# A two-phase transformer block in one kernel: wide clears moved into the attention steps, the split of the row maxima moved from VectorE to GpSimd, and its transposes to other slots

## The chip, the cores and the metric

The kernel runs on one core of a Trainium2 chip. The metric is the device time in microseconds of one execution. The engines are TensorE (PE; PEld is its weight load), VectorE (DVE), ScalarE (ACT), GpSimd (POOL) and SyncE (SP, which only issues DMA transfers here). Each runs its own instruction stream in order and waits for others by semaphores.

## What is computed

Images and text of 16 batch items become 708 tokens of 64 features each (196 patches, 512 text tokens). Then a first attention (linear, with normalised squares) and a second block (causal attention with experts, gate, small feed-forward with two norms) are each added to the tokens. Cut to what matters here:

```python
h = concatenate([patches(x) @ W + b, txt], axis=1)              # 16 x 708 x 64
h = h + attn(layernorm(h))                                      # first phase
# second phase, per batch item; 4 heads n, 4 experts e, d = 16
sx = einsum('bsh,ndh->bnsd', x, hl_w) + hl_b
q, k, v = einsum(sx, wq), einsum(sx, wk), einsum(sx, wv)
scores = einsum('bnesd,bntd->bnest', q, k) * d ** 0.5 + causal
att = softmax(scores, axis=-1)                                  # needs each row's maximum
qkv = where(pad, 0, einsum('bnest,bntd->bnesd', att, v))
gs = softmax(out @ gate_w + gate_b)
hn = layernorm(sum(qkv * gs) + resid)                           # norm "y"
hx = layernorm(fc2(relu(fc1(fx))) + fx)                         # norm "z"
h = h + fout * softmax(fout @ fgate_w.T)
```

## The kernel before

**Two phases.** The first phase works on pairs of batch items in steps -2 to 8 (`attention_step` on PE and the like on the other engines): patch matmuls, a layer norm (row sum L1054, centring L1057, square, root, `XN` on POOL at L613), the first attention, and the sum into `H`. Before the first step DVE makes the weights (`attention_weights`, L1002: a column mean L1007, its scaling L1009, the centred weights, the bias BVO at L1024). POOL adds that bias at L617 and the attention's result at L624.

**Slots.** The second phase runs iterations -2 to 16, each written out as 88 slots (4 heads of 22 units). Iteration `it` does four things at once for different batch items: scores, exponentials and weighted sums of item `it` (`C`), the row maxima of item `it + 1` (`M`), the input side of item `it + 2` (`A`: norm, transposes, projections, their three bf16 parts, DMA into `QA` and `KA`), and the output side of item `it - 1` (`D1`: gate, norms, feed-forward, output). Iteration -2 is woven into the steps of the first phase. Each slot has one unit of scores (PE L1153, two banks) with its exponentials (ACT L643) and one unit of maxima scores (PE L1168 and the mask L1171, three banks) with its reduction (DVE L824). Other work is pinned to slots by constants such as `PROJ_AT`, `FC1_AT`, `MAX0_AT`. POOL masks the exponentials (L506) ahead of the weighted sums on PE (L1191).

**The maxima.** The scores for the exponentials get the negated row maximum by three extra rows of the key and query operands, as three bf16 parts whose sum is the float32 maximum. Per half of the heads DVE joins `NM` and `NP` (L833), and then makes the parts in four small operations (L837 cast, L840 rest, L843 cast, L846 rest), one a slot, at slots 44 to 48 and 0 to 4. PE transposes the parts at slot `MAX0_AT` = 56 (half 0) and `MAX1_AT` = 11 (half 1) (`turn_maxima`, L1215), ACT copies them to `NT` (L657), and SP moves them into the last three rows of `QA` (L454, `max_in`). The scores need half 0 at slot 0 and half 1 at slot 44.

**The side bank.** All small matmuls share PSUM bank 7. `side_bank(name, count)` makes PE wait until the previous user of that bank has been copied out. The users in the order of the slots of before: V 3 and 5, maxima 11, selection (L1203, `raw`) 13 and 14, transposes 18 and 20, projections 22 and on, selection 35 and 36, FX 49 and 50, FC1 51 and 54, maxima 56, selection 57 and 58, FC2 60, projections 65 and 73, FO 76 and 78, selection 79 and 80, FG 82.

**Clears.** The lower rows of `QA` and `KA` (96 to 127) must be zero and one, and some other buffers cleared. DVE clears `QA[0]`, `KA[0]` and `KA[1]` as its first work (L1000). POOL clears small weight buffers (L604), then eight of thirteen entries of a list (`clear(0, CLEARS - 5)`, L606: XFT, NM, MT0, MT1, QA1), and the last five in iteration -1. `QA[1]` and `KA[1]` serve the items of odd number.

**SP's order** in an iteration: parts of half 1 of item `it + 1`, `max_in` of half 1 of item `it`, four mask transfers MK to MT (L468), parts of half 0 of item `it + 2`, `max_in` of half 0 of item `it + 1`, output. DVE's `pads` (L926, slots 25 and 30) writes MK anew and waits for the mask transfers.

Of the kernel before, what the change touches and what calls it, by code (L numbers as in the profile page):

```python
# [19 lines left out]
P = 128  # L20
# [4 lines left out]
E = 64  # L25
# [117 lines left out]
PIECES = ((12, 0, 0, BANK),  # L143
          (12, 0, BANK, SEQ),
          (18, 1, P, BANK),
          (18, 1, BANK, SEQ),
          (24, 2, 256, BANK),
          (24, 2, BANK, SEQ),
          (24, 3, 3 * P, BANK),
          (24, 3, BANK, SEQ),  # L150
          (27, 4, BANK, SEQ),
          (27, 5, 5 * P, SEQ))
# [12 lines left out]
MAX_STEPS = (  # L165
    "max_whole", "max1", "max_rest", "max2", "max3"
)
# [9 lines left out]
STEPS = {step: (group, steps) for group, steps in (("max_steps", MAX_STEPS), ("norm_steps", NORM_STEPS), ("ff_steps", FF_STEPS))  # L177
# [12 lines left out]
def build(nc, a, out):  # L190
    ctx = ExitStack()
    with ctx:
# [114 lines left out]
        def schedule(eng, iteration, its=range(-1, BATCH + 1), slots=None):  # L307
# [13 lines left out]
            for it in its:  # L321
                run(it, it % 2)

        EARLY = {(3, 1): (0, 5), (4, 1): (5, 9), (5, 1): (9, 14), (6, 0): (14, 19), (6, 1): (19, 21),
                 (7, 0): (21, 27), (7, 1): (27, 42), (8, 0): (42, 65), (8, 1): (65, SLOTS)}

        def early(eng, iteration, step, half):

            if (step, half) in EARLY:
                schedule(eng, iteration, (-2,), range(*EARLY[step, half]))  # L330

# [42 lines left out]
        OUT_LAG, NORM_LAG = 0, 8  # L374

# [5 lines left out]
        MAX0_AT, MAX1_AT = 56, 11  # L381
        CLEARS, WIDE_CLEARS = 13, 3
# [34 lines left out]
        def _(sp):  # L417
# [38 lines left out]
            def iteration(it, p, C, M, A, D1, prev_a, first):  # L456
# [4 lines left out]
                if prev_a:  # L461

                    sp.wait_ge(S("cleared"), 7)
# [22 lines left out]
        def _(pool):  # L486

            clears = [(XFT[0][E:P, :], 0.0), (XFT[0][E:E + 1, :], 1.0), (XFT[1][E:P, :], 0.0), (XFT[1][E:E + 1, :], 1.0), (NM[:, :, :], 0.0),
                      (MT[0][:, :, :], 1), (MT[1][:, :, :], 1), (QA[1][KDIM:P, :, :], 0.0), (OT[:, :], 1.0), (FXT[E:P, :], 0.0),
                      (FXT[E:E + 1, :], 1.0), (HXT[E:P, :], 0.0), (HXT[E:E + 1, :], 1.0)]  # L490
# [8 lines left out]
            def iteration(it, p, C, M, A, D1, prev_a, first, slots=range(SLOTS)):  # L499
# [9 lines left out]

                for slot in slots:  # L510
                    if slot == 10 and it_static(it) == -1:
# [5 lines left out]
                    if A:  # L517
                        b = it + 2
                        if slot == 8:
# [7 lines left out]
                        if slot == 9 and it_static(it) == -1:  # L527
                            pool.wait_ge(S("a_rstd"), 2)
                            clear(CLEARS - 5, CLEARS)
# [76 lines left out]
            clear(0, CLEARS - 5)  # L606

            for step in range(STEPS_FROM, PAIRS + 1):
                nx, back = step + 1, step - 1
                if 0 <= nx < PAIRS:  # L610
# [8 lines left out]
                                       ALU.add).then_inc(S("h_bias"), 1)  # L619
                early(pool, iteration, step, 0)  # L620
# [11 lines left out]
        def _(act):  # L632
            def iteration(it, p, C, M, A, D1, prev_a, first, slots=range(SLOTS)):
# [25 lines left out]
                for slot in slots:  # L659
# [11 lines left out]
                    if A:  # L671
                        b = it + 2
                        if slot == 4:
# [135 lines left out]
        def _(dve):  # L809
# [5 lines left out]
            def iteration(it, p, C, M, A, D1, prev_a, first, slots=range(SLOTS)):  # L815
                def maximum(b, slot):
# [10 lines left out]
                def split_maxima(b, half, step):  # L827

                    h8 = slice(half * 8, half * 8 + 8)
                    count = 2 * b + half + 1  # L830
                    if step == 0:
                        dve.wait_ge(S("maxed"), b * SLOTS + (half + 1) * SLOTS // 2)
                        stage(dve.tensor_tensor(NM[:, TILES - 2:TILES, h8], NM[:, TILES - 2:TILES, h8], NP[:, :, h8], ALU.min), "max_whole")  # L833
                    if step == 1:
                        done(dve, "max_whole", count)
                        at_least(dve, "max_psum", count - 2)
                        stage(dve.tensor_copy(NB[:, half, :, 0, :], NM[:, :, h8]), "max1")  # L837
                    if step == 2:
                        done(dve, "max1", count)
                        stage(dve.tensor_tensor(NR[:, :, :], NM[:, :, h8], NB[:, half, :, 0, :], ALU.subtract), "max_rest")  # L840
                    if step == 3:
                        done(dve, "max_rest", count)
                        stage(dve.tensor_copy(NB[:, half, :, 1, :], NR[:, :, :]), "max2")  # L843
                    if step == 4:
                        done(dve, "max2", count)
                        stage(dve.tensor_tensor(NB[:, half, :, 2, :], NR[:, :, :], NB[:, half, :, 1, :], ALU.subtract), "max3")  # L846
# [35 lines left out]
                for slot in slots:  # L882
                    if M:
# [12 lines left out]
                    if A:  # L896
# [3 lines left out]
                        if slot == 1:  # L900
# [3 lines left out]
                        if slot == 3:  # L904
                            done(dve, "a_sum", b + 1)
                            stage(dve.scalar_tensor_tensor(AC[:, :, :], s1(0), -1.0 / E, h, ALU.mult, ALU.add), "a_centred")
                        if slot == 6:
                            dve.wait_ge(S("a_squared"), b + 1)
                            stage(dve.reduce_sum(S1[:, 1, 0:TILES], AS[:, :, :], AX.X), "a_var")
                        if slot == 9:  # L910
# [548 lines left out]
```

## Time and profile before

| | |
|---|---|
| median of 3 runs | 1621.56 us (1620.51 to 1622.86) |
| profiled execution | 1619.91 us |
| its span | 1617.9 us |
| PE, DVE, ACT, POOL busy in the span | 87%, 78%, 58%, 47% |
| chain that ended last | PE 58%, DVE 23%, ACT 8%, issue 5%, POOL 5% |

The durations below come from the profiled execution. Its own time is 2.0 us over its span. "Busy" is a share over the whole span, while the start, the loop and the end of this kernel have different limits; the chain is the work followed back from the last instruction, so work that is on no chain can be removed without moving the end, as long as nothing else gets late. "Issue" is time in which an engine waited for nothing that the profile shows.

### The profile page before, as it was taken

The page shows a single profiled execution, that of the slowest core. Times are in us where ns is not written, and L with a number is a line of the kernel's source. Part 1 is how long each engine was busy: PE and PEld are TensorE (multiplying, and loading weights), DVE is VectorE, ACT ScalarE, POOL GpSimd, SP SyncE. Part 2 cuts the span into 40 slices and gives each one's busy share as a digit, 9 for nine tenths or more (in the row PEclk, how much of TensorE's full clock was granted, in tenths as well). Part 3 has the DMA queues.
Part 4 walks back from the last instruction along what each step waited for, and adds up shares of the span by engine and source line. Part 5 has one row for each costly group of instructions (what it writes and reads, how often), then busy time and mean ns, then how long its engine had stood idle before and what let it go on. Part 6 is the DMA issues. An engine that isn't in the chain of part 4 may idle for free.

```text
span 1617.9 us, 32919 instructions
## 1 busy us (share of the span) xinstructions
PE 1408.5 (87%) x12410; PEld 820.3 (51%) x12474; DVE 1269.9 (78%) x2512; ACT 936.3 (58%) x2039; POOL 765.9 (47%) x874
## 2 busy tenths in 40 slices
PE   4997689989898989899999989898989898988752
PEld 3885345545454545455554555454545454545331
DVE  7674797788889897979898888888888889787332
ACT  2543146666666666666666666665666666665740
POOL 6343223354546454545546454545454645433543
PEclk7998799999999999999999999999999999999985
DMA  5201452323222222323232323232322222230000
GB/s 210 91 31 24 49 74 36 40 36 45 36 35 32 35 34 32 40 36 45 35 45 36 45 36 45 36 45 36 45 35 35 32 35 32 34 41 2 6 6 4
DMA packets 59638, 65.83 MB, mean 41 GB/s; under 512 B 20312, under 2 KB 58200, under 8 KB 58456
## 3 DMA queue, kind: packets, MB, share of 16 engines
q1 hardware_dynamic: 59048, 62.59, 26.4%
q8 instruction: 99, 1.62, 0.5%
q10 hardware_dynamic: 432, 1.13, 0.2%
q14 instruction: 59, 0.48, 0.1%
HBM read 13.31 MB, written 2.90 MB: 10 GB/s over the span
## 4 chain that ended last, share of the span: by engine, by line
PE 58%; DVE 23%; ACT 8%; issue 5%; POOL 5%; SPq 0%; POOLq 0%; ACTq 0%; DVEq 0%
PE PS L1191 14%; PE PS L1153 11%; PE PS L1168 9%; DVE NM L824 9%; PE PS L1203 4%; ACT PT L643 4%; POOL S L579 4%; PE PS L1221 3%; PE PS L1171 2%; PE PS L1298 2%; DVE NP L824 2%; DVE Y L958 2%; DVE OT L853 2%; PE PS L1282 1%; PE PS L1303 1%
## 5 line engine op out<-in xcount | busy, mean ns | idle before, releaser
L643 ACT ACTIVATE PT<-PS 128x392 f32<-128x392 f32 (+3 forms) x1408 | 689.5, 522 | 280.5 <-PE PS L1153 269.4
L824 DVE TENSOR_REDUCE NM<-PS 128x1 f32<-128x452 f32 (+4 forms) x1216 | 690.1, 587 | 173.0 <-PE PS L1168 106.3
L1168 PE MATMUL PS<-KA,QA 125*128 125x452 bf16 (+5 forms) x2048 | 489.5, 291 | 55.2 <-DVE NM L824 21.0
L1153 PE MATMUL PS<-QA,KA 128*128 128x392 bf16 (+3 forms) x1344 | 460.1, 345 | 60.3 <-ACT PT L643 51.9
L506 POOL TENSOR_SCALAR_AFFINE_SELECT PT<-PT 128x512 f32<-128x512 f32 (+1 forms) x384 | 247.8, 654 | 296.9 <-ACT PT L643 289.6
L1191 PE MATMUL PS<-PT,VA 128*32 128x196 f32 (+4 forms) x5120 | 304.8, 365 | 0.4 <-POOL PT L506 0.4
L1168 PEld LDWEIGHTS PS<-KA,QA 125*128 125x128 bf16 (+1 forms) x2048 | 183.6, 100 | 181.3 <-DVE NM L824 75.9
L1153 PEld LDWEIGHTS PS<-QA,KA 128*128 128x128 bf16 (+1 forms) x1408 | 143.6, 103 | 247.2 <-ACT PT L643 159.6
L1171 PE MATMUL PS<-MASKB,IDB 128*128 128x128 bf16 (+3 forms) x896 | 225.9, 252 | 0.0
L1191 PEld LDWEIGHTS PS<-PT,VA 128*32 128x32 f32 x5120 | 137.4, 109 | 150.8 <-issue 119.3
L579 POOL TENSOR_TENSOR S<-S,NEG_HALF 128x24 f32<-128x24 f32 x32 | 137.5, 4296 | 2.7
L824 DVE TENSOR_REDUCE NP<-PS 128x2 f32<-128x392 f32 (+1 forms) x192 | 113.4, 599 | 27.9 <-PE PS L1171 27.6
L1203 PEld LDWEIGHTS PS<-W3S,OT 128*128 128x128 f32 x768 | 102.5, 191 | 27.8 <-ACT NT L657 11.8
L1203 PE MATMUL PS<-W3S,OT 128*128 128x84 f32 x768 | 104.8, 273 | 8.3 <-ACT NT L657 4.7
L1171 PEld LDWEIGHTS PS<-MASKB,IDB 128*128 128x128 bf16 (+1 forms) x896 | 89.1, 99 | 32.7 <-issue 0.2
L692 ACT COPY QR<-PS 128x354 f32<-128x354 f32 x96 | 43.6, 454 | 64.7 <-PE PS L1274 64.7
L853 DVE TENSOR_TENSOR OT<-PS,MT 128x708 f32<-128x708 f32 x64 | 56.9, 889 | 15.4 <-PE PS L1191 12.8
L543 POOL TENSOR_TENSOR Q<-QR,Q 128x354 bf16<-128x354 f32 x64 | 63.5, 992 | 5.3
L541 POOL TENSOR_SCALAR Q<-QR 128x354 bf16<-128x354 f32 x64 | 39.3, 615 | 55.4 <-DVE QR L921 53.0
L576 POOL TENSOR_SCALAR S<-S 128x24 f32<-128x24 f32 x32 | 6.8, 212 | 124.1 <-DVE S L868 124.1
L570 POOL TENSOR_SCALAR FMT<-FXT 64x384 bf16<-64x384 f32 x32 | 48.0, 1500 | 28.2 <-ACT FXT L728 27.9
L560 POOL TENSOR_TENSOR MIXP<-RAW,S 128x384 f32<-128x384 f32 x64 | 52.6, 895 | 7.2 <-DVE S L955 6.1
(195 smaller groups left out, 1620.1 us busy)
## 6 DMA issues: line engine op xcount, KB each, us to landing
QA<-Q SPq DMA_DIRECT2D x192, 177.0 KB, 6.4
X<-in_x SPq DMA_DIRECT2D x8, 1176.0 KB, 7.1
KA<-K SPq DMA_DIRECT2D x128, 44.2 KB, 6.8
KA<-K2B SPq DMA_DIRECT2D x64, 44.2 KB, 6.9
MT<-MK SPq DMA_DIRECT2D x64, 44.2 KB, 4.3
out<-OUT SPq DMA_DIRECT2D x16, 160.0 KB
H<-in_txt SPq DMA_DIRECT2D x8, 256.0 KB, 7.1
QA<-NT SPq DMA_DIRECT2D x32, 33.2 KB
```

Of the source, the lines that this page charges most:

```text
L506: pool.affine_select(out=PT[j][0:r, :, 0:r], in_=PT[j][0:r, :, 0:r], pattern=[[0, EXPERTS], [1, r]], compare_op=ALU.is_ge, fill=0.0, base= ...
L543: pool.tensor_tensor(low, src, mid, ALU.subtract).then_inc(S("q3"), 1)
L560: pool.tensor_tensor(MIXP[:, k6, :, :].rearrange("p k d e -> p k e d"), RAW[:, n, :, 0:RAWC].rearrange("p t (e c) -> p t e c", e=EXPERTS)[ ...
L579: pool.tensor_tensor(S1[:, v + 1, :], S1[:, v, :], NEG_HALF, ALU.pow).then_inc(S(f"{name}_rstd"), 1)
L643: act.activation(PT[j][0:r, e0:e0 + ne, lo - j * P:lo - j * P + w], PS[0:r, ring_bank(S_BANKS, p, slot), 0:ne * w].rearrange("p (e w) -> p ...
L824: dve.tensor_reduce(dst, PS[0:r, ring_bank(M_BANKS, 1 - p, slot), 0:ne * w].rearrange("p (e w) -> p e w", e=ne), AX.X, ALU.max, negate=Tru ...
L853: stage(dve.tensor_tensor(OT[:, 0:SEQ], PS[:, PV_BANK:PV_BANK + 2, :].rearrange("p a w -> p (a w)")[:, 0:SEQ], MT[q][:, n, :], ALU.mult), ...
L1153: pe.matmul(PS[0:r, ring_bank(S_BANKS, p, slot), 0:ne * w], KA[p][:, n, j * P:j * P + r], QA[p][:, h0:h0 + ne, lo:lo + w], start=True, sto ...
L1168: mm = pe.matmul(bank[:, e * w:(e + 1) * w], QA[q][0:P - MROWS, n * EXPERTS + e0 + e, s0:s0 + r], KA[q][0:P - MROWS, n, lo:lo + w], start= ...
L1171: mm = pe.matmul(bank.rearrange("p (e w) -> p e w", e=ne)[:, :, w - r:w], IDB[:, 0:r], MASKB[:, 0:r].rearrange("p (e w) -> p e w", e=1).br ...
L1191: mm = pe.matmul(PS[32 * e:32 * e + 32, PV_BANK + bank, at:at + hi - lo], VA[q][0:r, j, n, :], PT[j][0:r, e, lo - j * P:hi - j * P], start ...
L1203: mm = pe.matmul(side(TILES * SELC)[:, t * SELC:(t + 1) * SELC], OT[:, t * P:(t + 1) * P], SEL[:, n, :], start=True, stop=True)
```

## The change

- POOL's list of clears has 15 entries: the rows of `QA[1]` in two halves and written as float32, and `KA[1]`, which DVE no longer clears. POOL does six of them at once (XFT, NM, MT0). MT1, the two halves of QA1 and KA1 follow one at a time in the first four attention steps, behind POOL's bias add. The last five stay where they were.
- DVE keeps the joining of the maxima (now `whole_maxima`, slots 44 and 0). The four operations that make the bf16 parts are done by POOL, at slot 50 (half 0) and slot 7 (half 1), each waiting for the one before.
- The transposes of the parts and their copy move from slot 56 to 62 and from 11 to 16.
- DVE waits, at the first maximum of each half, until POOL has read the maxima of the item before. The maxima steps have semaphores of their own.
- PE no longer resets what it knows of the last user of the side bank at the start of an iteration.
- `EARLY`, `PIECES` and the slots of the norm are written by names; their values are the same.

```diff
-        MAX0_AT, MAX1_AT = 56, 11
-        CLEARS, WIDE_CLEARS = 13, 3
+        MAX0_AT, MAX1_AT = 62, 16
+        SPLIT0_AT, SPLIT1_AT = 50, 7
+        CLEARS, WIDE_CLEARS, FIRST_CLEARS = 15, 2, 6
...
+            def zero_rows(half):
+
+                h8 = HEADS * EXPERTS // 2
+                return QA[1][KDIM:P, half * h8:(half + 1) * h8, :].rearrange("p h w -> p (h w)").bitcast(F32)
+
             clears = [(XFT[0][E:P, :], 0.0), (XFT[0][E:E + 1, :], 1.0), (XFT[1][E:P, :], 0.0), (XFT[1][E:E + 1, :], 1.0), (NM[:, :, :], 0.0),
-                      (MT[0][:, :, :], 1), (MT[1][:, :, :], 1), (QA[1][KDIM:P, :, :], 0.0), (OT[:, :], 1.0), (FXT[E:P, :], 0.0),
-                      (FXT[E:E + 1, :], 1.0), (HXT[E:P, :], 0.0), (HXT[E:E + 1, :], 1.0)]
+                      (MT[0][:, :, :], 1), (MT[1][:, :, :], 1), (zero_rows(0), 0.0), (zero_rows(1), 0.0), (KA[1][KDIM:P, :, :], 1.0),
+                      (OT[:, :], 1.0), (FXT[E:P, :], 0.0), (FXT[E:E + 1, :], 1.0), (HXT[E:P, :], 0.0), (HXT[E:E + 1, :], 1.0)]
...
+                def split_maxima(b, half):
+
+                    h8 = slice(half * 8, half * 8 + 8)
+                    count = 2 * b + half + 1
+                    pool.wait_ge(S("max_whole"), count)
+                    at_least(pool, "max_psum", count - 2)
+                    pool.tensor_copy(NB[:, half, :, 0, :], NM[:, :, h8]).then_inc(S("max1"), 1)
+                    pool.wait_ge(S("max1"), count)
+                    pool.tensor_tensor(NR[:, :, :], NM[:, :, h8], NB[:, half, :, 0, :], ALU.subtract).then_inc(S("max_rest"), 1)
+                    pool.wait_ge(S("max_rest"), count)
+                    pool.tensor_copy(NB[:, half, :, 1, :], NR[:, :, :]).then_inc(S("max2"), 1)
+                    pool.wait_ge(S("max2"), count)
+                    pool.tensor_tensor(NB[:, half, :, 2, :], NR[:, :, :], NB[:, half, :, 1, :], ALU.subtract).then_inc(S("max3"), 1)
+
                 for slot in slots:
+                    if M and slot == SPLIT0_AT:
+                        split_maxima(it + 1, 0)
+                    if C and slot == SPLIT1_AT:
+                        split_maxima(it, 1)
...
-            clear(0, CLEARS - 5)
+            clear(0, FIRST_CLEARS)
...
+                    if 1 <= nx <= CLEARS - 5 - FIRST_CLEARS:
+                        pool.wait_ge(S("h_bias"), nx + 1)
+                        clear(FIRST_CLEARS + nx - 1, FIRST_CLEARS + nx)
...
+                    if slot % (SLOTS // 2) == 0:
+                        at_least(dve, "max_rest", 2 * (b - 1) + slot // (SLOTS // 2) + 1)
...
-                        if SLOTS // 2 <= slot < SLOTS // 2 + 5:
-                            split_maxima(it + 1, 0, slot - SLOTS // 2)
-                    if C and slot < 5:
-                        split_maxima(it, 1, slot)
+                        if slot == SLOTS // 2:
+                            whole_maxima(it + 1, 0)
+                    if C and slot == 0:
+                        whole_maxima(it, 1)
...
-            for dst, value in ((QA[0][KDIM:P, :, :], 0.0), (KA[0][KDIM:P, :, :], 1.0), (KA[1][KDIM:P, :, :], 1.0)):
+            for dst, value in ((QA[0][KDIM:P, :, :], 0.0), (KA[0][KDIM:P, :, :], 1.0)):
                 dve.memset(dst, value).then_inc(S("wide_cleared"), 1)
...
-                if slots.start == 0:
-                    last_taken[:] = ["img_in_h", 2 * PAIRS] if it == -2 else ["raw", HEADS * (it - 1) + HEADS - 1]
+                if it == -2 and slots.start == 0:
+                    last_taken[:] = ["img_in_h", 2 * PAIRS]
```

## Rows read from the trace of the kernel before

**Rows 1.** The stretches: us, busy us of each engine (instructions), granted clock, DMA share, GB/s

```profile
325.00:1435.00 1110.00, 1020.28 (x9322) 575.30 (x9366) 945.97 (x1893) 707.97 (x1542) 571.27 (x662) 1.00 0.29 38
24.80:31.60 6.80, 1.34 (x5) 0.92 (x6) 4.97 (x15) 3.17 (x6) 2.21 (x2) 0.50 0.02 8
```

**Rows 2.** The timeline, 0 to 45 us: start us, us, engine, line, operation [idle before]

```profile
12.26 9.54 POOL L496 MEMSET QA<- 32x11328 bf16 x1
...
13.09 8.75 DVE L1009 TENSOR_SCALAR CM<-CM 128x2 f32<-128x2 f32 x1
...
15.07 0.26 ACT L799 COPY H<-PS 68x128 f32<-68x128 f32 x1
...
23.97 0.95 DVE L1054 TENSOR_REDUCE ST<-H 128x12 f32<-128x768 f32 x1
...
33.35 2.93 PE L1387 MATMUL PS<-XNT,WKBD 128*128 128x512 f32 x4 [0.89 <-ACT XNT L751]
```

**Rows 3.** The timeline, 45 to 72 us

```profile
47.85 1.46 PE L1387 MATMUL PS<-XNT,WKBD 128*128 128x512 f32 x4
...
58.32 1.81 POOL L624 TENSOR_TENSOR H<-H,TMP 128x768 f32<-128x768 f32 x1 [4.30 <-DVE TMP L1115]
```

**Rows 4.** Who waited for whom: us in total, times

```profile
  PEld PS L1203: 11.8, 15
```

**Rows 5.** The chain of one iteration, 680 to 766 us: start us, us, what

```profile
697.18 0.31 PE PS L1215 x6
697.51 0.75 ACT NT L657
...
703.64 0.46 DVE Y L973
...
707.65 0.59 ACT PT L643
```

**Rows 6.** Groups of instructions of VectorE by line and shape

```profile
L837 DVE CAST NB<-NM 128x48 bf16<-128x48 f32 x32 | 13.5, 423 | 0.0
L843 DVE CAST NB<-NR 128x48 bf16<-128x48 f32 x32 | 13.5, 421 | 0.0
...
L840 DVE TENSOR_TENSOR NR<-NM,NB 128x48 f32<-128x48 f32 x32 | 10.3, 323 | 0.0
...
L846 DVE TENSOR_TENSOR NB<-NR,NB 128x48 bf16<-128x48 f32 x32 | 6.7, 209 | 0.0
```

**Rows 7.** The chain in the iteration before the first and behind it

```profile
202.33 0.50 DVE NR L840
...
227.29 0.49 DVE NR L840
```

**Rows 8.** The timeline of GpSimd, 680 to 768 us

```profile
690.69 1.51 POOL L570 TENSOR_SCALAR FMT<-FXT 64x384 bf16<-64x384 f32 x1 [1.33 <-ACT FXT L728]
...
708.66 0.21 POOL L576 TENSOR_SCALAR S<-S 128x24 f32<-128x24 f32 x1 [1.88 <-DVE S L868]
...
728.71 0.84 POOL L585 TENSOR_TENSOR OUT<-FO,S 128x384 f32<-128x384 f32 x1 [4.66 <-DVE S L997]
...
735.54 0.20 POOL L522 TENSOR_SCALAR S<-S 128x6 f32<-128x6 f32 x1 [3.29 <-DVE S L909]
```

**Rows 9.** The timeline of VectorE, 680 to 775 us

```profile
693.57 0.54 DVE L969 SCALAR_TENSOR_TENSOR HXT<-PS,FMT 64x384 f32<-64x384 f32 x1
...
751.63 0.44 DVE L926 TENSOR_SCALAR MK<-QR 64x354 uint8<-64x354 f32 x1
```

**Rows 10.** The timeline of TensorE, two places of that iteration

```profile
703.22 1.18 PE L1191 MATMUL PS<-PT,VA 128*32 128x384 f32 x16
...
741.89 0.38 PE L1168 MATMUL PS<-KA,QA 125*128 125x512 bf16 x1
```

**Rows 11.** The timeline of the DMA queue of SyncE

```profile
740.25 2.78 SPq L468 DMA_DIRECT2D MT<-MK  x4
```

**Rows 12.** The mask transfers (L468), from issue to landing

```profile
DMA to landing us min/median/max: 2.1/4.3/9.1
```

More of the change, by code:

```diff
@@ L176 @@
 )
-STEPS = {step: (group, steps) for group, steps in (("max_steps", MAX_STEPS), ("norm_steps", NORM_STEPS), ("ff_steps", FF_STEPS))
+STEPS = {step: (group, steps) for group, steps in (("norm_steps", NORM_STEPS), ("ff_steps", FF_STEPS))
          for step in steps}
@@ L322, in schedule, with early_slots @@
                 run(it, it % 2)
-        EARLY = {(3, 1): (0, 5), (4, 1): (5, 9), (5, 1): (9, 14), (6, 0): (14, 19), (6, 1): (19, 21),
-                 (7, 0): (21, 27), (7, 1): (27, 42), (8, 0): (42, 65), (8, 1): (65, SLOTS)}
+        def early_slots():
+            cuts = (0, A_AT[3] - 1, A_AT[5], TURN_AT[0] - 4, TURN_AT[0] + 1, TURN_AT[1] + 1, PROJ_AT[1], PROJ_AT[2] + 3, PROJ_AT[4], SLOTS)
+            places = ((3, 1), (4, 1), (5, 1), (6, 0), (6, 1), (7, 0), (7, 1), (8, 0), (8, 1))
+            return {place: cuts[n:n + 2] for n, place in enumerate(places)}
         def early(eng, iteration, step, half):
-            if (step, half) in EARLY:
-                schedule(eng, iteration, (-2,), range(*EARLY[step, half]))
+            if (step, half) in early_slots():
+                schedule(eng, iteration, (-2,), range(*early_slots()[step, half]))
         def apart(eng):
@@ L374, in build @@
         OUT_LAG, NORM_LAG = 0, 8
+        A_AT = (1, 3, 4, 6, 8, 9)
         PROJ_AT = (22, 27, 39, 42, 65, 73)
@@ L518, in iteration @@
                         b = it + 2
-                        if slot == 8:
+                        if slot == A_AT[4]:
                             done(pool, "a_var", b + 1)
@@ L526, in iteration @@
                                                ).then_inc(S("a_rstd"), 1)
-                        if slot == 9 and it_static(it) == -1:
+                        if slot == A_AT[4] + 1 and it_static(it) == -1:
                             pool.wait_ge(S("a_rstd"), 2)
@@ L672, in iteration @@
                         b = it + 2
-                        if slot == 4:
+                        if slot == A_AT[2]:
                             done(act, "a_centred", b + 1)
@@ L823, in maximum, with whole_maxima @@
                     dve.wait_ge(S("max_scores"), b * SLOTS + slot + 1)
+                    if slot % (SLOTS // 2) == 0:
+                        at_least(dve, "max_rest", 2 * (b - 1) + slot // (SLOTS // 2) + 1)
                     dve.tensor_reduce(dst, PS[0:r, ring_bank(M_BANKS, 1 - p, slot), 0:ne * w].rearrange("p (e w) -> p e w", e=ne), AX.X, ALU.max,
                                       negate=True).then_inc(S("maxed"), 1)
-                def split_maxima(b, half, step):
+                def whole_maxima(b, half):
                     h8 = slice(half * 8, half * 8 + 8)
[L830 to L846, printed above, removed]
+                    dve.wait_ge(S("maxed"), b * SLOTS + (half + 1) * SLOTS // 2)
+                    stage(dve.tensor_tensor(NM[:, TILES - 2:TILES, h8], NM[:, TILES - 2:TILES, h8], NP[:, :, h8], ALU.min), "max_whole")
                 def sums(b, n, q):
@@ L899, in iteration @@
                         s1 = lambda x: S1[:, x, 0:TILES].rearrange("p (t o) -> p t o", o=1).broadcast_to((P, TILES, E))
-                        if slot == 1:
+                        if slot == A_AT[0]:
                             if it_static(it) == -2:
@@ L1209, in turn_maxima @@
                     side_bank("max_sbuf", 2 * b + half + 1)
-                    done(pe, "max3", 2 * b + half + 1)
+                    pe.wait_ge(S("max3"), 2 * b + half + 1)
                     bank = PS[0:24, MISC, 0:SEQ // 2].bitcast(BF16)
```

32 lines of the change are left out of this document (15 added, 17 removed).

## The prediction

> **What bounds the kernel now.** I read the page first, then the stretches, then the chain that ended last, then who waits for whom. Of the 1617.9 us span, the long middle part (325 to 1435 us, thirteen iterations of 85.4 us) has PE busy for 1020 of 1110 us and DVE for 946 [rows 1]. So PE sets the pace on average, but DVE is close enough to set it locally. POOL is busy half of the time. The start is a separate matter: there nothing is full, and the order of a few instructions decides.
>
> At the start, POOL clears the 32 lower rows of QA1 from 12.26 us for 9.54 us. DVE, behind its own three wide clears, starts a two-column multiply (L1009) at 13.09 us. It takes 8.75 us and ends at 21.84, just after POOL's clear, which ends at 21.80 [rows 2]. An operation of 128x2 has no such work in it: it stood behind POOL's clear. All of DVE's weight preparation stands behind it, and the first row sum of the image (L1054) starts only at 23.97 us, though ACT had the image in H at 15.33 [rows 2].
>
> In the loop, the interesting place is slots 56 to 66. At slot 56 PE transposes the three bf16 parts, ACT copies them out (NT, 0.75 us on the chain, [rows 5]) and only then may PE use the shared bank for the selection matmuls of slot 57. This wait occurs in 15 iterations, 11.8 us in total in front of weight loads, 0.79 us each [rows 4].
>
> **The change, part by part.** *The first clears.* Removed ahead of the attention steps: POOL's 9.54 us clear (11328 elements, 0.84 ns each), one of its two uint8 clears and DVE's third clear, both of 2832 elements, 2.4 us at that rate [rows 2]. With them gone POOL is done 2.4 us before 12.26, at about 9.9 us, DVE reaches L1009 at about 10.5, and the weights, 2.1 us behind it as before (21.84 to 23.97), are made by about 12.8. What is late next is ACT's copy of the image, 15.33. So L1054 starts at about 15.4 in place of 23.97: **8.6 us** earlier. Behind it the same chain follows (row sum, centring, square, root, main weights, XN), so the gain is carried whole to the first transposes.
>
> *Is it kept?* The input loads don't hold it: from 24.8 to 31.6 us the DMA share is 0.02 [rows 1], so all that was issued has landed before the steps want it, and the steps behind run by their own chain. What may differ is PE's clock. In that stretch it was granted 0.50, the lower level of 1.2 GHz, while PE had almost nothing to do (1.34 of 6.8 us busy). The first K matmuls then took 2.93 us [rows 2], where the same four took 1.46 one step later [rows 3]. In after this pause is 8.6 us shorter. If none of the lower level is left, some 3 us more are won (this group's 1.47 and about as much in its neighbours); if it lasts longer into the step, as much is lost. I take 0, and 2 us to either side.
>
> *The moved clears.* Four clears (MT1, two halves of QA1's rows, KA1), one in each of the first four steps behind the bias add. QA1's rows are now two float32 halves of 2832 elements, 2.4 us each at 0.84 ns per element, as are KA1 and MT1. The pause of POOL behind that add is 4.30 us [rows 3] in the steps where it is shortest, so each is hidden with 1.8 us to spare. Cost 0; without the cover 9.7 us. SP's wait for the seventh clear and PE's for the last come after the attention steps, so nobody waits for the later ones.
>
> *The three parts.* DVE loses four small operations per half: 423 + 323 + 421 + 209 ns = 1.38 us, twice an iteration [rows 6]. That is 44 us of DVE's busy time, and it is tempting to count it. But on the chain these four lines have pieces only in iteration -1 (DVE-bound there) and the first slots of iteration 0, the two largest 0.50 and 0.49 us [rows 7]; in no later one. At slots 44 to 48 the chain is PE and ACT, and DVE's work is over before the next thing waits for it. So I count 1.5 us once (bounds 0.99, the two pieces, and 2.75, all eight operations) and 0 in the loop.
>
> *The four operations on POOL.* Price of one: a POOL operation on 128x24 took 0.21 us, a multiply of 128x384 took 0.84 [rows 8]. The pieces have 48 columns, so they lie near the first: about 0.25 each, with waits 1.3 us for four (by the second row up to 4 x 0.84 + 0.3 = 3.7). At slot 7 POOL stands idle for 3.29 us before the variance arrives [rows 8], so it is covered. At slot 50 it stands idle for 1.33 us before FMT [rows 8]; and FMT ends at 692.20 while DVE wants it at 693.57 [rows 9], another 1.37 us. Masks behind it are needed six slots later. Cost 0; at the upper price 3.66 - 1.33 - 1.37 = 0.96 us an iteration. The Trainium skill (GPSIMD Engine Reference, section Engine selection) speaks against the move: two-input elementwise work is about twice as slow on GpSimd. As an estimate by that page, 1.38 us becomes 2.76, 1.43 over the pause and 0.06 over pause and slack together: about 1 us in the whole run. The trace of before shows none of these operations on POOL.
>
> *The slots of the transposes.* They go from slot 56 to 62, and from 11 to 16. The stall at slot 57 goes: 0.79 us on the weight load side, of which I reckon 0.5 as real, since PE's own pipe was still busy for part of it. The six transposes (0.31 us on the chain, [rows 5]) also leave a stretch that PE bounds (57 to 61). At slot 62 they stand behind the weighted sums of that slot, 703.22 to 704.40 [rows 10]; DVE's fc2, for which the bank must wait, ends at 704.10 [rows 5], so no new wait. But slots 61 to 65 are a stretch where the chain runs through DVE and then ACT (to 707.65, [rows 5]): the transposes delay the maxima scores of slot 63, and NT's 0.74 us now stands before the exponentials of slot 63. Won: 0.5 + 0.3 = 0.8 us ahead of slot 62; given back: 0.3. I take **0.5 us** an iteration, bounds -0.25 (the full 0.31 and 0.74 given back for 0.8) and 1.1 (0.79 and 0.31 won, nothing given back). Times 15: 7.5 us. Slot 16 has PE, ACT and the bank free (the raw copy of slot 14 is out by then): 0.
>
> *Queues and waits.* SP issues max_in of half 1 at slot 16 in place of 11, and the four mask transfers (MK to MT) are queued behind it. They took 2.78 us to issue, the first at 740.25 [rows 11], and 2.1 to 9.1, median 4.3 us, to land [rows 12]. The maxima scores of slot 16 are at 741.89 to 742.27 [rows 10]; with 0.4 for the transposes and 0.74 for NT, NT is out at about 743.4, max_in takes 0.8, the last transfer is issued at about 746.3 and lands at 750.6 by the median. DVE's pads (L926, 751.63 [rows 9]) waits for them, and behind it all maxima are queued. Slack 1.0 us: still covered. DVE's new wait on max_rest is for the batch before, long done; PE's first side bank of an iteration now waits for fg_logits of slot 83, also done. max_in of half 0 has 26 slots left.
>
> **Sum.** 8.6 + 1.5 + 7.5 = 17.6 us off the profiled run's own 1619.91: 1602.3. That run lies 1.65 below the median of the runs shown (1621.56), so the forecast is **1604.0 us**.
>
> **Rivals.**
> - *The loop gives nothing (slots 62 to 66 take it back).* For it: the chain there is DVE and ACT, and both get work. Against: the stall moved had its own time. Only the start and iteration -1: 10.1 us, 1611.5. 22%.
> - *DVE's relief counts in the loop.* For it: DVE is 85% busy in the loop (946 of 1110 us, [rows 1]). Against: the chain. At 0.9 us more per iteration, 13.5 us: 1590.5. 10%.
> - *The start moves less*, because the lower clock lasts longer or because a later meeting point (the first keys and queries by DMA) is fixed. Half of 8.6 lost: 1608.3. 8%.
> - *POOL's pieces are dear* (the 0.84 us row): FMT is late by 0.96 us in 15 iterations, 14.4 us: 1618.4. 4%.
> - *Slower: the mask transfers take the place of the stall.* If they land 9.1 us after issue (the maximum seen), at 755.4, pads and all maxima behind it wait 3.8 us in 14 iterations: 53 us, 1657. It decides from a wait of 1.26 us each (17.6 / 14), a landing of 6.6 us. For it: SP's order. Against: the key and query transfers, behind which they landed before, are over by then, so the landing should be shorter. 4%.
>
> **How the numbers follow.** The forecast has 52%, the rivals 22, 10, 8, 4 and 4. The range takes in the clock's 2 us either way, the loop's bounds down to the flat case and most of its upper one (1595): 1597 to 1614; it leaves out the two dear cases and most of the DVE case. The least that a measurement of this kernel can tell from no change is about 0.2%, 3.2 us: faster by more 94%, within it 2% (the dear POOL case lies at its edge), slower 4%.
>
> **What would show it.** L1009 takes 0.1 to 0.2 us, L1054 starts at 15.4, and PE's first maxima scores come 8 to 9 us earlier. The clears stand in POOL's pauses, 2.4 us each. The wait of L1203 for NT is gone, and iterations take 84.9 us. Wrong would be: iterations of 85.4 or more, FMT or a mask waited for, DVE idle before L926, or an L1054 that still starts near 24 us.

## The result, and the profile after

The changed kernel takes 1599.23 us (median of 4 runs, 1598.7 to 1600.48) beside 1622.1 us before (4 runs, 1620.51 to 1622.86). The ratio is 0.9861, 95% interval 0.9844 to 0.9878. The forecast was 1604.0 us with a range of 1597 to 1614. So the direction and the range hold (by 2.2 us at the lower end), and the gain is larger than was worked out: 22.9 us of the medians in place of 17.6, and 21.0 us when both kernels ran again later. The profiled run of after took 1600.48 us, the longest of its four, and that of before took 1619.91 us, under the lowest of the four that its median is taken from; so the two profiles lie 19.4 us apart, less than the medians.

From the page of after, the busy times and the chain:

```profile
PE 1406.9 (88%) x12410; PEld 824.9 (52%) x12474; DVE 1232.3 (77%) x2383; ACT 932.1 (58%) x2039; POOL 800.6 (50%) x1004
...
PE 61%; DVE 19%; ACT 8%; issue 5%; POOL 5%; DMA 0%; SPq 0%; POOLq 0%; ACTq 0%
```

DVE is busy for 37.6 us less and POOL for 34.7 us more. The operations that left DVE add up to more (44 us of the four groups of [rows 6], 8.6 of the multiply, 2.4 of the clear), but neighbours on an engine overlap in the trace (in before L840 runs from 688.03 to 688.47 and the next reduction starts at 688.39), and busy time counts an overlap once. That DVE's share of the chain falls from 23% to 19% isn't yet a saving; the landmarks below say where the time went. The long stretch of [rows 1] in after, with the columns of that row:

```profile
325.00:1435.00 1110.00, 1024.17 (x9408) 582.75 (x9459) 934.09 (x1805) 709.89 (x1553) 607.54 (x771) 1.00 0.28 38
```

The start in after, which answers to [rows 2] (L1025 was L1009, L828 was L799, L1070 was L1054, L1403 was L1387):

```profile
7.21 2.46 POOL L504 MEMSET MT<- 128x2832 uint8 x1
...
10.13 0.17 DVE L1025 TENSOR_SCALAR CM<-CM 128x2 f32<-128x2 f32 x1
...
15.58 0.26 ACT L828 COPY H<-PS 68x128 f32<-68x128 f32 x1
15.87 0.95 DVE L1070 TENSOR_REDUCE ST<-H 128x12 f32<-128x768 f32 x1 [3.35 <-ACT H L828]
16.78 4.19 PE L1343 MATMUL PS<-X,W1S 128*64 128x196 f32 x24
...
25.26 2.93 PE L1403 MATMUL PS<-XNT,WKBD 128*128 128x512 f32 x4 [0.89 <-ACT XNT L780]
...
32.95 2.46 POOL L504 MEMSET MT<- 128x2832 uint8 x1
```

The multiply takes 0.17 us in place of 8.75. The row sum now waits for ACT's copy of the image, as forecast, and starts at 15.87 in place of 23.97. The first matmuls on the keys still take 2.93 us. The first of the moved clears stands at 32.95.

Who waits for whom in after, which answers to [rows 4] (L1219 was L1203, L686 was L657, L596 was L570):

```profile
ACT NT L686 <- PE PS L1231: 27.3, 16, 10.2
...
POOL FMT L596 <- ACT FXT L757: 12.6, 15, 4.7
PEld PS L1219 <- ACT FXT L762: 9.5, 15, 0.7
```

The selection (L1219) no longer waits for NT. What remains is 9.5 us for FXT, in front of another head's selection. The chain at slot 62 of after (answers to [rows 5]):

```profile
690.80 0.31 PE PS L1231 x6
691.10 0.27 PE PS L1169
691.38 0.22 PE PS L1184
...
691.78 0.49 ACT PT L672
```

The six transposes are still on the chain with their 0.31 us, but the copy NT (0.75 us on the chain before) isn't.

To see where the gain arises I took the same instructions in both traces and subtracted their starts. The landmarks are POOL's XN of each step, DVE's mixture Y of slot 31 (one an iteration), and the two POOL powers of an iteration, at slots 37 (norm "y") and 67 ("z"). "After, again" is the changed kernel profiled once more, in the last experiment.

| stretch | predicted | after | after, again |
|---|---|---|---|
| to the first XN (29.39 before) | 8.6 | 8.09 | 8.34 |
| the steps, to the last XN (118.29) | 0 | 0.12 | -0.95 |
| to the mixture of iteration 1 (329.96) | 2.5 | 1.02 | 3.00 |
| 13 iterations, to the mixture at 1438.57 | 6.5 | 11.01 | 11.11 |
| from there to the last power (1600.11) | 0 | -0.82 | -0.80 |
| sum | 17.6 | 19.42 | 20.70 |

(The 2.5 are the 1.5 of iteration -1 and two iterations at 0.5.) In the loop each iteration gives 0.85 us (85.28 us become 84.43): 0.59 between the powers of slots 37 and 67, where slots 56 and 62 lie, and 0.26 in the rest.

### The profile page after: what moved, and what is told of

It is laid out like the page before. It is cut to its first block, busy times and chain, and to the rows that moved or that the text cites. A ratio compares the mean times of both kernels' runs of the same rounds, so it can differ in the third digit from the quotient of the medians.

```text
span 1598.5 us, 32935 instructions
## 1 busy us (share of the span) xinstructions
PE 1406.9 (88%) x12410; PEld 824.9 (52%) x12474; DVE 1232.3 (77%) x2383; ACT 932.1 (58%) x2039; POOL 800.6 (50%) x1004
## 3 DMA queue, kind: packets, MB, share of 16 engines
q8 instruction: 99, 1.62, 0.5%
## 4 chain that ended last, share of the span: by engine, by line
PE 61%; DVE 19%; ACT 8%; issue 5%; POOL 5%; DMA 0%; SPq 0%; POOLq 0%; ACTq 0%
PE PS L1207 15%; PE PS L1169 12%; PE PS L1184 10%; DVE NM L855 8%; ACT PT L672 5%; PE PS L1219 4%; POOL S L605 4%; PE PS L1237 3%; PE PS L1187 2%; PE PS L1314 2%; DVE Y L974 2%; PE PS L1290 2%; DVE OT L869 2%; PE PS L1298 1%; PE PS L1319 1%
## 5 line engine op out<-in xcount | busy, mean ns | idle before, releaser
L514 POOL TENSOR_SCALAR_AFFINE_SELECT PT<-PT 128x512 f32<-128x512 f32 (+1 forms) x384 | 254.5, 671 | 289.7 <-ACT PT L672 283.0
L1219 PEld LDWEIGHTS PS<-W3S,OT 128*128 128x128 f32 x768 | 103.8, 192 | 16.4 <-ACT FXT L762 9.5
L1219 PE MATMUL PS<-W3S,OT 128*128 128x84 f32 x768 | 103.2, 270 | 3.6 <-ACT FXT L762 2.5
L596 POOL TENSOR_SCALAR FMT<-FXT 64x384 bf16<-64x384 f32 x32 | 48.0, 1500 | 12.9 <-ACT FXT L757 12.6
```

Of the source, the lines that this page charges most:

```text
L514: pool.affine_select(out=PT[j][0:r, :, 0:r], in_=PT[j][0:r, :, 0:r], pattern=[[0, EXPERTS], [1, r]], compare_op=ALU.is_ge, fill=0.0, base= ...
L1219: mm = pe.matmul(side(TILES * SELC)[:, t * SELC:(t + 1) * SELC], OT[:, t * P:(t + 1) * P], SEL[:, n, :], start=True, stop=True)
```

## The experiments

### The clears alone

The kernel before with the clears moved, and nothing else.

```diff
-        CLEARS, WIDE_CLEARS = 13, 3
+        CLEARS, WIDE_CLEARS, FIRST_CLEARS = 15, 2, 6
...
-            clear(0, CLEARS - 5)
+            clear(0, FIRST_CLEARS)
...
+                    if 1 <= nx <= CLEARS - 5 - FIRST_CLEARS:
+                        pool.wait_ge(S("h_bias"), nx + 1)
+                        clear(FIRST_CLEARS + nx - 1, FIRST_CLEARS + nx)
```

> The kernel before with the moved clears alone. Theory (DVE's small multiply stood behind POOL's 9.54 us clear): the multiply takes 0.1 to 0.2 us, the first row sum of the image starts at about 15.9 in place of 23.97, the first step's transposes 8.1 us earlier, and the iterations stay at 85.4 us: 8 us less in all. Rival (only the 2.4 us clear that DVE is spared counts): 2 to 3 us less. Rival (the clears in the steps push POOL's next work): the gain shrinks from step to step.

Measured: 1611.12 us (1610.88 to 1611.43) beside 1620.38, ratio 0.9941 (0.9926 to 0.9956). The first XN comes 8.39 us earlier, the last one 8.83, and the loop keeps it: 8.28 at iteration 1, 8.82 thirteen iterations later, 0.04 an iteration. The clears are the whole of the start and nothing of the loop.

### The slots alone

```diff
-        MAX0_AT, MAX1_AT = 56, 11
+        MAX0_AT, MAX1_AT = 62, 16
```

> The kernel before with the transposes of the maxima at slots 62 and 16 alone; the parts are still made by DVE at slots 44 to 48 and 0 to 4. Theory (the loop's gain is the stall at slot 57 and what PE is spared ahead of slot 62): iterations get shorter by 0.6 to 0.85 us, 9 to 12 us in all, as in the changed kernel. Rival (the gain is DVE's relief): iterations stay at 85.4 us.

Measured: 1609.39 us, ratio 0.9932 (0.9918 to 0.9947). The loop gives 0.78 an iteration (0.15 to 10.29 over thirteen), the run's end 11.05. Two constants are worth more than all the clears (11.0 us of the medians beside 9.3; together 20.3, where the changed kernel run again gave 21.0). DVE still makes the parts here, so only the slots differ. The gain arises here: in the iteration at 700 us it stands at 3.30 us at the mixture of slot 31, at 4.18 at the raw copy of slot 57 (ACT's copy of the selection out of the side bank), and at 3.88 at that of slot 79. So 0.88 us are won and 0.30 given back. Ahead of the mixture of iteration 1 the slots gave nothing (0.15 us by then), so of the forecast's 15 iterations 14 paid.

### Half 0 back to slot 56

The changed kernel with one number of before.

```diff
-        MAX0_AT, MAX1_AT = 62, 16
+        MAX0_AT, MAX1_AT = 56, 16
```

> The changed kernel with the transposes of half 0 back at slot 56. Theory: 0.6 us more per iteration, 9 us in 15 iterations, all of it between the first norm of one iteration (slot 37) and the second (slot 67), and the wait of the selection matmuls for ACT's copy is back with 0.8 us each. Rival (DVE's relief at slots 44 to 48 is the gain): no change to the changed kernel.

Measured: 1608.5 us (1605.98 to 1610.5), ratio 0.9924 (0.9909 to 0.9939). That is 9.3 us more than the changed kernel, as expected. Between slots 37 and 67 the gain is 0 now, and 0.27 an iteration is left (8.45 to 11.91). The wait of the selection for NT is back with the total of before:

```profile
PEld PS L1219 <- ACT NT L686: 11.8, 15, 0.8
```

So slot 62 is worth 0.6 an iteration, with the parts on POOL as with DVE. In the last iteration this run also lost 2.7 us of its gain (12.05 to 9.39).

### Half 1 back to slot 11

```diff
-        MAX0_AT, MAX1_AT = 62, 16
+        MAX0_AT, MAX1_AT = 62, 11
```

> The changed kernel with the transposes of half 1 back at slot 11. The changed kernel wins about 0.25 us an iteration between slot 67 and slot 37 of the next, for which I had counted nothing. If the slot of half 1 is the cause, this run loses 0.25 us an iteration, 3 to 4 us in all; if DVE's relief at slots 0 to 4 is, it stays at the changed kernel's time.

Measured: 1600.91 us (1600.36 to 1601.21), ratio 0.9878 (0.9862 to 0.9895). The loop gives 0.69 an iteration (9.99 to 18.94), 0.16 less than after. Beside after, the raw copy of slot 13 comes 0.38 us late and 0.21 of it is made up by the mixture of slot 31: the same trade as at slot 57, at a smaller size. I had put this slot at 0. Of the 0.25 us that were looked for, 0.16 belong to the slot; 0.11 are left, as in the next run.

### Both slots back

```diff
-        MAX0_AT, MAX1_AT = 62, 16
+        MAX0_AT, MAX1_AT = 56, 11
```

> The changed kernel with both transposes at their old slots (56 and 11), so that of the loop's changes only the parts made by GpSimd are left, beside the clears. Slots alone on the kernel before gave 0.78 us an iteration, the changed kernel 0.85. If DVE's relief is worth the rest, iterations here get shorter by 0.05 to 0.1 us, and the run is at 1609 to 1611; if it is worth nothing, as I had forecast, the run stands at the 1611.1 of the clears alone.

Measured: 1612.44 us (1610.96 to 1613.59), ratio 0.9951 (0.9934 to 0.9967). This kernel differs from "the clears alone" by the move of the four operations to POOL, with the waits that belong to it, and by what PE knows of the side bank. It isn't faster than that run (0.9941, the intervals overlap). In the traces there is a gain: 0.11 an iteration in the loop in place of 0.04 (9.06 to 10.50), and from the last step to iteration 1 it gains 1.0 us where the other lost 0.5, so 1.5 us. In the profiled run it was lost again at the end. Its gain falls from 10.50 to 9.19 us in iteration 14, where the granted clock is 0.91 from 1430 to 1450 us (1.00 in "the clears alone"), and to 6.76 in the last one, where the windows show the lower clock earlier:

```profile
1540.00:1560.00 20.00, 15.43 (x135) 8.47 (x134) 3.90 (x10) 8.21 (x19) 4.94 (x8) 0.83 0.04 10
```

In "the clears alone" the same 20 us were:

```profile
1540.00:1560.00 20.00, 13.10 (x136) 7.78 (x135) 5.16 (x12) 8.57 (x20) 6.20 (x9) 0.93 0.05 11
```

### Only KA1's clear moved

The kernel before with KA1's clear given to POOL, in the first attention step; QA1's long clear stays at the start.

```diff
-        CLEARS, WIDE_CLEARS = 13, 3
+        CLEARS, WIDE_CLEARS, FIRST_CLEARS = 14, 2, 8
...
-            for dst, value in ((QA[0][KDIM:P, :, :], 0.0), (KA[0][KDIM:P, :, :], 1.0), (KA[1][KDIM:P, :, :], 1.0)):
+            for dst, value in ((QA[0][KDIM:P, :, :], 0.0), (KA[0][KDIM:P, :, :], 1.0)):
```

> The kernel before with only KA1's clear moved from DVE into GpSimd's first attention step; QA1's clear of 9.54 us stays ahead of the steps. Theory: DVE reaches the small multiply 3 us earlier and then stands behind GpSimd's clear until 21.8 us as before, so the row sum of the image still starts at 24.0 and the time doesn't change. Rival (the start is the sum of DVE's own work): 2.4 to 3 us less.

Measured: 1613.69 us, ratio 0.9961 (0.9946 to 0.9976). The expectation missed. The timeline of its start:

```profile
7.21 4.98 POOL L496 MEMSET MT<- 128x2832 uint8 x2
...
10.12 2.08 DVE L1012 TENSOR_SCALAR CM<-CM 128x2 f32<-128x2 f32 x1
...
12.24 9.54 POOL L496 MEMSET QA<- 32x11328 bf16 x1
...
15.44 0.95 DVE L1057 TENSOR_REDUCE ST<-H 128x12 f32<-128x768 f32 x1 [1.02 <-ACT H L802]
...
19.17 2.70 DVE L1032 CAST IDB<-IDENT 128x128 bf16<-128x128 f32 x1
19.30 2.63 DVE L1033 CAST MASKB<-W2S 128x128 bf16<-128x128 f32 x1
```

I had expected no gain. With one clear less on DVE the multiply arrived at 10.12, while POOL was clearing MT1. It ended at 12.20, with that clear, and ahead of the next one (12.24). So it was held by a clear, but by a short one: it went in between two of them. Later the two casts, 0.22 us each in after, were held until QA1's clear ended (21.8), and XN came 6.11 us earlier, where "the clears alone" had 8.39. The last step kept 5.9.

### The multiply folded into two-input operations

All clears in place as before; the column mean is scaled inside the subtraction.

```diff
-                dve.tensor_scalar(CM[:, :], CM[:, :], 1.0 / E, None, ALU.mult).then_inc(S("w_mean"), 1)
...
-                        dve.tensor_tensor(w[eb, eb], wkq[eb, n, :], CM[eb, n:n + 1].broadcast_to((E, E)), ALU.subtract
-                                          ).then_inc(S("w_attn"), 1)
+                        dve.scalar_tensor_tensor(w[eb, eb], CM[eb, n:n + 1].broadcast_to((E, E)), -1.0 / E, wkq[eb, n, :],
+                                                 ALU.mult, ALU.add).then_inc(S("w_attn"), 1)
```

> The kernel before, all clears where they were, but the small multiply L1009 (one input, SBUF to SBUF) is dropped and its factor goes into the four subtractions behind it, as multiply-adds of two SBUF inputs. The Trainium skill (SBUF - State Buffer, section SBUF: two separate sides) says that a VectorE operation with two SBUF inputs is held only by a GpSimd operation that reads SBUF, and a clear reads nothing. By that rule the four run while QA1's clear is under way, the weights are done at about 15.5, the row sum starts at about 16 to 17, and 7 us are won without moving a clear. Rival (any VectorE operation on SBUF pairs is held by any GpSimd operation): the first multiply-add ends at 21.9, and nothing is won.

Measured: 1613.66 us, ratio 0.9961 (0.9948 to 0.9974).

```profile
12.24 9.54 POOL L496 MEMSET QA<- 32x11328 bf16 x1
...
13.08 0.47 DVE L1012 SCALAR_TENSOR_TENSOR WKBD<-CM,W2S 64x64 f32<-64x64 f32 x2
...
15.40 0.95 DVE L1052 TENSOR_REDUCE ST<-H 128x12 f32<-128x768 f32 x1
16.39 0.96 DVE L1055 SCALAR_TENSOR_TENSOR XC<-ST,H 128x768 f32<-128x768 f32 x1
...
19.12 2.74 DVE L1027 CAST IDB<-IDENT 128x128 bf16<-128x128 f32 x1
19.25 2.68 DVE L1028 CAST MASKB<-W2S 128x128 bf16<-128x128 f32 x1
```

While the same clear runs, two-input operations take their usual 0.47 and 0.96 us, row sums 0.95, and copies out of PSUM their usual times; the one-input cast from SBUF to SBUF is held, 2.74 us, to the end of the clear. What was worked out for the start, "it stood behind POOL's clear", is shown: the clear didn't move, and XN came 6.1 us earlier once the one-input multiply was folded into the subtractions. I had expected 7. The held casts kept DVE until 21.93, ahead of the reciprocal that XN waits for. The Trainium skill (SBUF — State Buffer, section "SBUF: two separate sides") has this as a lock on the ports that GpSimd and VectorE share, taken for a whole instruction by whichever starts first, and wanted by a two-input operation of VectorE only against a GpSimd operation that reads SBUF. The rows agree: the two-input forms went on beside a clear, which reads nothing.

### QA1's clear as two float32 halves, at the start

The kernel before with the other form of the clear, in the old place.

```diff
-        CLEARS, WIDE_CLEARS = 13, 3
+        CLEARS, WIDE_CLEARS = 14, 3
...
-(QA[1][KDIM:P, :, :], 0.0), (OT[:, :], 1.0)
+(zero_rows(0), 0.0), (zero_rows(1), 0.0), (OT[:, :], 1.0)
```

> The kernel before, with GpSimd's clear of QA1's rows written as two float32 halves of 2832 elements in place of one of 11328 bf16, both still at the start, in place. Tells the form of the clear from its place. Theory A (form is most of it): the two halves take 2.4 us each, 4.8 in place of 9.54; the two-column multiply is held until one of them or both end, at 14.6 or 17.1, so the row sum starts at 16.8 to 19.3 and 4.7 to 7.2 us of the start's 8 are won, ratio 0.9955 to 0.997. Theory B (float32 takes twice as long per element, so the bytes count): the halves take 4.8 us each, nothing is won, ratio 1.0.

Measured: 1612.17 us, ratio 0.9954 (0.9939 to 0.9968), the first of the two theories.

```profile
12.24 4.96 POOL L501 MEMSET QA<- 32x2832 f32 x2
...
13.08 1.64 DVE L1014 TENSOR_SCALAR CM<-CM 128x2 f32<-128x2 f32 x1
...
16.86 0.95 DVE L1059 TENSOR_REDUCE ST<-H 128x12 f32<-128x768 f32 x1
```

Two float32 halves take 4.96 us where the bf16 form took 9.54 for the same bytes: the time goes by the element (0.88 and 0.84 ns), not by the byte. The multiply is held for 1.64 us, to 14.72, and gets in between the halves. XN comes 7.10 us earlier, of 8.09 in after. So most of the start's gain needed no move at all: the clear was split and written in wider elements. No run has one of the two without the other.

### POOL's four operations twice

The changed kernel with the cast, rest, cast, rest done a second time (the same values into the same places).

```diff
+                    pool.tensor_copy(NB[:, half, :, 0, :], NM[:, :, h8]).then_inc(S("again"), 1)
+                    pool.wait_ge(S("again"), base + 1)
+                    pool.tensor_tensor(NR[:, :, :], NM[:, :, h8], NB[:, half, :, 0, :], ALU.subtract).then_inc(S("again"), 1)
...
+                    pool.wait_ge(S("again"), base + 4)
```

> The changed kernel with GpSimd's four operations done twice (the same values, written again). They took 0.22, 0.27, 0.22 and 0.27 us, about 1.2 us with their waits. Theory (covered by GpSimd's pauses ahead of the variance at slot 8 and of the mask at slot 50): the second group eats the rest of the cover at slot 50, where 1.33 us of pause and 1.37 us of slack were; 2.4 us are still within 2.7, so 0 to 0.2 us an iteration, 0 to 3 us in all. Rival (masks and what follows them are late at once): 1.2 us an iteration, 18 us.

Measured: 1601.0 us (1600.41 to 1601.55), ratio 0.9882 (0.9868 to 0.9897). The loop gives 0.875 an iteration (9.96 to 21.34), as much as in after: 1.3 us more on POOL at slots 7 and 50 cost nothing there. In the last iteration 3.3 us of the gain were lost (22.07 to 18.82), with a granted clock of 0.80 in one stretch:

```profile
1520.00:1540.00 20.00, 16.17 (x118) 7.75 (x122) 4.63 (x9) 11.78 (x27) 8.07 (x8) 0.80 0.00 1
```

What the pieces cost in after, grouped by line and shape:

```profile
L530 POOL TENSOR_TENSOR NB<-NR,NB 128x48 bf16<-128x48 f32 x32 | 8.8, 274 | 2.6
L526 POOL TENSOR_TENSOR NR<-NM,NB 128x48 f32<-128x48 f32 x32 | 8.8, 274 | 2.7
L524 POOL CAST NB<-NM 128x48 bf16<-128x48 f32 x32 | 7.4, 231 | 0.2 <-DVE NM L862 0.2
L528 POOL CAST NB<-NR 128x48 bf16<-128x48 f32 x32 | 7.1, 223 | 2.1
```

That is 1.00 us for four, where DVE took 1.38 [rows 6]. But DVE's means hold waiting. The cast L837 took 0.17 us in 17 of its 32 places and 0.69 to 0.85 in 14, for the same 48 columns. In the second row below it ended at 730.70, just behind an operation of POOL (L590, 729.63 to 730.66):

```profile
687.47 0.17 DVE L837 CAST NB<-NM 128x48 bf16<-128x48 f32 x1
...
729.98 0.72 DVE L837 CAST NB<-NM 128x48 bf16<-128x48 f32 x1
```

The shortest records of the four are 0.17, 0.19, 0.17 and 0.19 us, 0.72 in all. So POOL is the slower engine for them, 1.4 times in the subtractions (274 against 190 ns), and part of what DVE was relieved of was waiting.

### Half 0 at slot 68

The changed kernel with its transposes of half 0 later still.

```diff
-        MAX0_AT, MAX1_AT = 62, 16
+        MAX0_AT, MAX1_AT = 68, 16
```

> The changed kernel with the transposes of half 0 at slot 68 in place of 62. Theory A (slot 56 was bad because the bank was wanted by the selection at slot 57; any slot with a free bank will do): slot 68 also stands behind weighted sums and three slots behind the projection of slot 65, so within 0.15 us an iteration of slot 62, the ratio 0.985 to 0.989. Theory B (slot 62 gave its 0.60 us because it lies in a stretch where the chain runs through DVE and ACT while PE has time): at slot 68, where PE is full, the six transposes cost PE their 0.31 us again, so 0.3 us an iteration, 4 to 5 us, is lost, the ratio 0.989 to 0.991.

Measured: 1603.45 us (1601.82 to 1605.99), ratio 0.9899 (0.9883 to 0.9916), beside 1599.03 for slot 62 on the same chip: 4.4 us slower. The loop gives 0.45 an iteration (10.16 to 16.02). Theory B has the size. Its reason holds in half: the 0.31 us of the transposes are on the chain at both slots; what is new is ACT. Between the powers of slots 37 and 67 this run still gives 0.88 us an iteration, and it gives back 0.42 in the rest, where after gains 0.26. The chain at slot 68:

```profile
695.98 1.45 PE PS L1207 x32
697.43 0.31 PE PS L1231 x6
697.76 0.74 ACT NT L686
698.50 0.50 ACT PT L672
```

In after NT lay off the chain, and here its 0.74 us are on it, ahead of the exponentials.

### The changed kernel again

The kernel is the changed one as it stands.

> The changed kernel once more, unchanged, beside the other two on one chip: ratio to the kernel before 0.986 as before (0.984 to 0.988). Its profile tells what the granted clock does from one execution to the next: if the losses in the last iterations (up to 3.7 us in single profiles) belong to the execution and not to the kernel, the places differ from the first profile's; if they belong to the kernel, iteration 14 loses its 0.85 us again.

Measured: 1599.03 us (1598.2 to 1599.65) beside 1620.01, ratio 0.987 (0.9855 to 0.9884). The loop gives 0.855 an iteration. Iteration 14, which gains 0.7 us in "the slots alone", loses 0.8 us again. The window there, first of after:

```profile
1430.00:1450.00 20.00, 18.07 (x149) 10.36 (x149) 13.25 (x27) 9.04 (x19) 8.97 (x13) 0.91 0.01 2
```

and again, in the second profile:

```profile
1430.00:1450.00 20.00, 18.91 (x164) 10.62 (x163) 13.25 (x26) 9.65 (x20) 7.71 (x12) 0.91 0.01 2
```

In the kernel before, this stretch had a granted clock of 1.00. So this dip came in both profiles of the changed kernel. The stretch ahead of the loop differs between them: from the last step to iteration 1 one profile has 1.02 us of gain, the other 3.00, of which 0.95 only make up for the steps ahead of it.

## Why the forecast was right, and where not

**The start: mechanism right, 8.6 was 8.1 to 8.3.** The multiply was held by the clear (shown by the fold and by the float32 halves), and the next late thing was ACT's copy of the image. It stood at 15.58 in place of 15.07: the first matmul on the weights, which waits for their load, began 0.20 us later (8.36 for 8.16), the patch matmuls took 0.07 us more, and the two transposes ahead of the copy took 0.44 and 0.42 us where before had 0.30 and 0.27. In "the clears alone", with transposes of 0.30 and 0.27, the copy was at 15.27 and XN 8.39 us early. The clock term of 0 held: the first key matmuls took 2.93 us in both kernels. The profile's granted clock for those 3 us is 0.50 in before and 1.00 in after, at the same 2.93 us; why it differs there is open.

**The moved clears: right.** 2.46, 2.45, 2.46 and 2.45 us, each in a pause; "the clears alone" lost nothing by them.

**Iteration -1: 1.5 us, borne out by many profiles together.** A single profile doesn't settle it: from the last step to iteration 1 the changed kernel gave 1.02 us in one profile (granted clock 0.83 from 180 to 200 us) and 3.00 in the other (0.91). But from the first XN to the mixture of iteration 1, the seven profiles of kernels with the parts on POOL gained 0.80 to 2.45 us, mean 1.62, and the five with the parts on DVE -0.91 to 0.65, mean -0.05. "The slots alone" is one of the five, with 0.13, so the slots have no share in it. As an estimate from these twelve, the move was worth 1.7 us there. The 2.5 of the table were too much by the 1.0 of its two iterations.

**DVE's relief in the loop: 0 was 0.07.** An estimate from two runs (0.11 less 0.04): 1 us in the whole run, of 44 us in DVE's records. It takes in the new waits and PE's bank, which no run has apart. The rival that counted it at 0.9 us an iteration is out. Reading the chain rather than the busy share was the right step.

**POOL's operations: right.** I took 0.25 us each; they took 0.22 to 0.27, and doubling them cost the loop nothing. The Trainium skill (GPSIMD Engine Reference, section Engine selection) has two-input elementwise work about twice as slow on GpSimd, and one-input work at roughly the same rate. My 2.76 us doubled the two casts as well, which have one input, and started from DVE durations that hold waiting. The rows have 1.00 us, and for a two-input operation 274 ns against 190, 1.4 times: the direction of the rule, at a smaller factor, and the measurement decides. The pause of 1.33 us at slot 50 was filled as drawn: the pieces follow POOL's work on Q, start at 676.55, and end 0.18 us before FMT's input is there:

```profile
676.55 0.22 POOL L524 CAST NB<-NM 128x48 bf16<-128x48 f32 x1
...
677.50 0.27 POOL L530 TENSOR_TENSOR NB<-NR,NB 128x48 bf16<-128x48 f32 x1
677.95 1.52 POOL L596 TENSOR_SCALAR FMT<-FXT 64x384 bf16<-64x384 f32 x1 [0.18 <-ACT FXT L757]
```

**The slots: the term that missed.** I took 0.5 an iteration for slot 62 and 0 for slot 16, over 15 iterations 7.5 us in all. They are 0.6 and 0.16 over 14 iterations, and alone they took 11.05 us off. For slot 62 I had 0.8 won and 0.3 given back; it is 0.88 and 0.30. For slot 16 the error was of another kind. I asked whether the new slot was free, and it was; I didn't ask whether the old one held somebody. It did: maxima 11, selection 13, the same pair of users of the side bank as 56 and 57, two slots apart in place of one. Slot 16 wins 0.38, less 0.21 given back. That the shared bank is the reason at slot 11 is argued from this order; what the run shows is the 0.16.

**The queue: covered, with more room than I gave.** SP's rows of after, and the landing (issues, size, median us):

```profile
729.67 0.77 SPq L457 DMA_DIRECT2D QA<-NT  x1
730.56 2.52 SPq L471 DMA_DIRECT2D MT<-MK  x4
```

```profile
MT<-MK SPq DMA_DIRECT2D x64, 44.2 KB, 2.2
```

The last mask transfer is issued at 733.08 and lands by the median at 735.3; DVE's first pads of that iteration start at 738.03, 2.7 us later, where I had 1.0. The landing of 4.3 us was the wrong number to carry over: issued three microseconds later, the transfers landed in 2.2 by the median. The longest still took 9.1, but no loss of 53 us is in the result, and the slower rival is out.

**Sizes.** The loop gave 11.0 us in place of 6.5, an error of 4.5. The stretches before and behind the loop fell short of their terms by 2.7 us in the profile of after and by 1.5 in the other, so the sums of 19.4 and 20.7 lie nearer to 17.6 than the loop's term does. That nearness is luck: two errors of opposite sign. The range reached down to 1597, and the two medians of the changed kernel, 1599.23 and 1599.03, lie 2 us inside it.

## What to carry to other kernels

Before a small operation is moved or blamed, look at its duration beside the same form elsewhere: a two-column multiply of 8.75 us is held by somebody, and the cure may be the form of the blocker (wider elements, shorter pieces) or of the held one (two inputs) as well as a move. When a shared buffer has several users, list them by slot and ask of each old place whom it holds, not only of the new place whether it is free. A copy that stands ahead of critical work belongs in a slot where its engine has a pause: the same transposes were worth about 0.6 us an iteration at slot 62 and 0.2 at slot 68, counted from slot 56 (0.85 and 0.45 less 0.27). And a mean duration can hold waiting: compare the shortest record with the mean before a price is carried to another engine.

## What the runs showed of the hardware that I had not expected

- A clear on GpSimd held one-input SBUF-to-SBUF operations of VectorE (0.17 us became 8.75, 2.08 and 1.64; 0.22 became 2.7) and let two-input operations, row sums and PSUM copies through. The held one got in between two clears (12.20 before 12.24). In the loop of before, the cast L837 took 0.72 us in place of 0.17 where it ended just behind a two-input operation of GpSimd (L590).
- GpSimd's clear goes by the element: 11328 bf16 in 9.54 us, the same bytes as 5664 float32 in 4.96.
- GpSimd did casts and subtractions of 48 columns in 223 to 274 ns. VectorE's means for the same were 209 to 423 ns, but its shortest records 169 to 190.
- The dip of the granted clock at 1430 to 1450 us (0.91) came in both profiles of the changed kernel and in that of "both slots back", and in none of the ten others. Why it comes there isn't shown. Behind 1438 us some profiles lost none of their gain and one lost 3.7 us of it, so a single profile doesn't measure 0.2% here.
